# Causal mask of a grouped cross attention carried in the score contraction, with two key groups per contraction

## The edit

The contraction has 120 rows: 48 for two key groups (3 terms of 16 features), one for the padding, 15 and 48 rows for the causal mask with eight rows for the negated maxima between them. The queries carry 0/1 steps in the 63 mask rows and the keys one -1e30 each. The eight groups make four quarters. Q2 holds one element. The mask products are gone.

```diff
-QR = GD // 2
+NQ, QR = 4, GD // 4
 CR = 3 * QR
-KR = CR + 1
-MR = KR + NG
+X0 = 64
+XR = X0 + NG
+H = 64
+MR = XR + H - (X0 - CR)
...
-           "wqs": 16, "r15": 18.5, "r16": 20.4, "r17": 23.7, "r17b": 25.7, "mx0": 27.1, ...
-           "c": 32.9, "sm": 34.4, "s0": 34.5, ...
+           "wqs": 16, "r15": 18.5, "r16": 20.4, "rt0": 23.7, "rt1": 24.7, "rt2": 25.7, "rt3": 26.7, "mx0": 27.1, ...
+           "c": 32.9, "s0": 34.5, ...
...
-           "r17": 24.6, "r17b": 26.4, ...
+           "rt0": 24.6, "rt1": 25.5, "rt2": 26.4, "rt3": 27.2, ...
...
-    "POOL": {..., "kL": 29.5, ...
+    "POOL": {..., "kL": 21.3, ...
...
-        qN = two("qN", [P, HG * 2, 3, QR], f32r)
-        Q2_all = sb("Q2", [P, 2 * 2 * HG * P], f32r)
-        kN = two("kN", [P, 2, MR + 1], f32r)
+        qN = two("qN", [P, HG * NQ, XR], f32r)
+        Q2_all = sb("Q2", [P, NQ * HG * P], f32r)
+        kN = two("kN", [P, NQ, XR], f32r)
...
# POOL, kL
-                gp.tensor_copy(KL[0:MR, :]..., KA[b % 2][0:MR, :, 0:H]).then_inc(S["kl"], 1)
+                gp.tensor_tensor(KL[0:XR, :]..., KA[b % 2][0:XR, :, 0:H].bitcast(f32),
+                                 later[0:XR, :].unsqueeze(1).to_broadcast([XR, NG, H]), ALU.add).then_inc(S["kl"], 1)
...
# ACT
-            def q_rows(hf):
+            def q_rows(t):
                 def f(b):
-                    act.wait_ge(S["qT"], nth("qT", b, hf + 1))
-                    if hf == 0 and b >= 2:
-                        act.wait_ge(S["s"], nth("s", b - 2, 6))
-                    copy(Q2[b % 2][0:CR, hf, :, :, :], R_PS[b % 2][0:CR, :]...).then_inc(S["Q2"], 1)
+                    act.wait_ge(S["qT"], nth("qT", b, t + 1))
+                    if t == 0 and b >= 1:
+                        act.wait_ge(S["s"], nth("s", b - 1, 6))
+                    copy(Q2[0:XR, t, :, :, :], R_PS[b % 2][0:XR, :]...).then_inc(S["Q2"], 1)
...
-                for g in range(NG):
-                    hf = g // HG
-                    last = ac.activation(KA[b % 2][0:MR, g, :], o[0:MR, hf * P:(hf + 1) * P], ACT.Copy, scale=own8[0:MR, g:g + 1])
+                for n in range(2):
+                    last = ac.activation(KA[b % 2][0:XR, :, :].rearrange("p (t n) m -> p n t m", n=2)[:, n, :, :], o[0:XR, :].rearrange("p (t m) -> p t m", t=NQ),
+                                         ACT.Copy, scale=own2[0:XR, n:n + 1])
...
-                        last = copy(Q2[b % 2][CR:MR, :, half, 2 * pair:2 * pair + 2, :]..., ring_bank("c", b)[at:at + 1 + NG, 0:P]...[1 + NG, 2, P])
+                        last = copy(Q2[X0:XR, :, half, 2 * pair:2 * pair + 2, :]..., ring_bank("c", b)[at:at + NG, 0:P]...[NG, NQ, P])
...
# PE
-            def q_half(hf):
+            def q_quarter(n):
                 def f(b):
...
                     else:
-                        pe.wait_ge(S["Q2"], nth("Q2", b, 1))
+                        pe.wait_ge(S["Q2"], nth("Q2", b, n))
                     for h in range(HG):
-                        last = t.matmul(R_PS[b % 2][0:CR, h * P:(h + 1) * P], qN[b % 2][:, 2 * h + hf, :, :]..., identr[:, :], start=True, stop=True)
+                        last = t.matmul(R_PS[b % 2][0:XR, h * P:(h + 1) * P], qN[b % 2][:, NQ * h + n, :], identr[:, :], start=True, stop=True)
...
-                for hf in range(2):
-                    last = t.matmul(o[0:MR, hf * P:(hf + 1) * P], kN[b % 2][:, hf, 0:MR], identr[:, :], start=True, stop=True)
+                for n in range(NQ):
+                    last = t.matmul(o[0:XR, n * P:(n + 1) * P], kN[b % 2][:, n, :], identr[:, :], start=True, stop=True)
...
# PE, mx
-                        pe.wait_ge(S["Q2"], nth("Q2", b, 2))
-                    if pair < 2:
-                        t.matmul(o[:, :], queries(b, 1, pair), keys..., start=True, stop=False)
-                        last = t.matmul(...[:, :, H:], nident[:, :], causHr[:, :]..., start=False, stop=True)
-                    else:
-                        t.matmul(..., nident[:, :], causHr[:, :]..., start=True, stop=False)
-                        for n in range(2):
-                            last = t.matmul(..., queries(b, 0, n), keys[:, :, 0:H], start=False, stop=n == 1)
+                    if pair == 0:
+                        pe.wait_ge(S["Q2"], nth("Q2", b, 2 * hf + 2))
+                    if u == 2:
+                        pe.wait_ge(S["kl"], nth("kl", b))
+                    for n in range(2):
+                        quarter = 2 * hf + n
+                        if pair < 2:
+                            last = t.matmul(o[:, 2 * P * n:2 * P * (n + 1)], queries(quarter, 1, pair), KA[...2 * quarter:2 * quarter + 2, :]..., start=True, stop=True)
+                        else:
+                            for heads in range(2):
+                                last = t.matmul(o[:, P * (2 * heads + n):...], queries(quarter, 0, heads), KL[0:MR, P * quarter:P * (quarter + 1)], start=True, stop=True)
...
# PE, s
-                    if hf == 0:
-                        o = ring_bank(f"s{i}", b)
-                    else:
-                        o = masked(i, b)
+                    o = ring(f"s{i}", b)
...
-                            keys, queries = KA[b % 2][0:MR, HG * hf + 2 * kind + u, :], Q2[b % 2][0:MR, hf, 1, :, :]
+                            keys, queries = KA[b % 2][0:MR, HG * hf + 2 * kind + u, :], Q2[0:MR, 2 * hf + kind, 1, :, :]
```

More of the change, by code:

```diff
@@ L45 @@
 NDST = 8
-C1 = 3 * P + 4 * DC + NG
+C1 = 3 * P + 4 * DC + 2 + XR - CR + NQ * (XR - CR)
 C2 = P + NE + NE + NFULL + SLOTS + NE + 4 + TOP + NB + 1
@@ L135, in decoder_kernel @@
         at0 += 4 * DC
-        own8 = con[:, at0:at0 + NG]
+        own2, qcols = con[:, at0:at0 + 2], con[:, at0 + 2:at0 + 2 + XR - CR]
+        kcols = con[:, at0 + 2 + XR - CR:].rearrange("p (t c) -> p t c", t=NQ)
         cob = sb("cob", [P, C2])
@@ L145, in decoder_kernel @@
         iota_k, tok8 = cob[:, at0 + 4:at0 + 4 + TOP], cob[:, at0 + 4 + TOP:]
-        nident, identr, causalr, causTr = (sb(n, [P, P], f32r) for n in ("nident", "identr", "causalr", "causTr"))
-        causLr, causHr = sb("causLr", [P, H], f32r), sb("causHr", [P, H], f32r)
+        nident, identr, causalr = (sb(n, [P, P], f32r) for n in ("nident", "identr", "causalr"))
         strict16, base16, ones16, ones = sb("strict16", [P, P], bf16), sb("base16", [P, NE], bf16), sb("ones16", [P, P], bf16), sb("ones", [P, P])
@@ L173, in decoder_kernel @@
         prob, probT, oT_sb = (two(n, [P, P]) for n in ("prob", "probT", "oT_sb"))
-        qN = two("qN", [P, HG * 2, 3, QR], f32r)
-        Q2_all = sb("Q2", [P, 2 * 2 * HG * P], f32r)
-        Q2 = [Q2_all[:, p * 2 * HG * P:(p + 1) * 2 * HG * P].rearrange("p (f a h n) -> p f a h n", f=2, a=2, h=HG) for p in range(2)]
-        kN = two("kN", [P, 2, MR + 1], f32r)
+        qN = two("qN", [P, HG * NQ, XR], f32r)
+        qN3 = [q[:, :, 0:CR].rearrange("p a (t c) -> p a t c", t=3) for q in qN]
+        Q2_all = sb("Q2", [P, NQ * HG * P], f32r)
+        Q2 = Q2_all[:, :].rearrange("p (t a h n) -> p t a h n", t=NQ, a=2, h=HG)
+        kN = two("kN", [P, NQ, XR], f32r)
         kN3 = [k[:, :, 0:CR].rearrange("p f (t c) -> p f t c", t=3) for k in kN]
@@ L210, in decoder_kernel @@
         xblk = [u.rearrange("p (j d) -> p j d", j=2) for u in [pool_a[:, n * 2 * PITCH:(n + 1) * 2 * PITCH] for n in range(4)]
-                + [u[:, :, :, :].rearrange("p a t c -> p (a t c)")[:, 0:2 * PITCH].bitcast(f32) for u in qN]]
+                + [u[:, :, :].rearrange("p a c -> p (a c)")[:, 0:2 * PITCH].bitcast(f32) for u in qN]]
         flat, room = PT[:, :, :, :].rearrange("p s h n -> p (s h n)"), iter(range(0, 4096, 2 * NI))
@@ L349, in _ @@
                 if q == 4:
-                    sp.wait_ge(S["qT"], nth("qT", NB - 1, 2))
+                    sp.wait_ge(S["qT"], nth("qT", NB - 1, NQ))
                 if q >= FEED:
@@ L493, in mk @@
                 act.wait_ge(S["w_first"], 16)
-                for p in range(2):
-                    copy(Q2[p][CR:KR, :, :, :, :].rearrange("p f a h n -> p (f a h n)"), own8[CR:KR, 0:1].to_broadcast([1, 2 * HG * P]))
+                copy(Q2_all[X0:P, :].rearrange("p (r n) -> p r n", n=H), seen[X0:P, :].unsqueeze(1).to_broadcast([P - X0, 2 * NQ * HG, H]))
             def r7(b):
@@ L529, in r16 @@
                 act.wait_ge(S["rs2"], nth("rs2", b))
-                ac.activation(qN[b % 2][:, :, 0:2, :], R_PS[b % 2][:, 0:D].rearrange("p (a c) -> p a c", c=QR).unsqueeze(2).to_broadcast([P, HG * 2, 2, QR]),
+                ac.activation(qN3[b % 2][:, :, 0:2, :], R_PS[b % 2][:, 0:D].rearrange("p (a c) -> p a c", c=QR).unsqueeze(2).to_broadcast([P, HG * NQ, 2, QR]),
                               ACT.Copy, scale=rstd["ln2"][b % 2][:, :]).then_inc(S["qh"], 1)
-            def q_rows(hf):
+            def q_rows(t):
                 def f(b):
-                    act.wait_ge(S["qT"], nth("qT", b, hf + 1))
-                    if hf == 0 and b >= 2:
-                        act.wait_ge(S["s"], nth("s", b - 2, 6))
```

(68 more changed lines are left out.)

32 lines of the change are left out of this document (12 added, 20 removed), and 6 rows, old and new, of the table AT.

## The program it belongs to

```python
q = (Q @ w_q.T).reshape(B, S, G, HG, HD)     # G = 8, HG = 4, HD = 8
k = (K @ w_k.T).reshape(B, S, G, HD)
v = (V @ w_v.T).reshape(B, S, G, HD)
scores = jnp.einsum('bnghd,bmgd->bnghm', q, k) / scale
scores = jnp.where(pad, NEG_INF, scores)
scores = jnp.where(causal, scores, NEG_INF)
attn = jax.nn.softmax(scores, axis=-1)
out = jnp.einsum('bnghm,bmgd->bnghd', attn, v).reshape(B, S, D)
return out @ w_o.T + b_o
```

## Where the time went without the edit

| what | value |
|---|---|
| time, median of 3 runs | 534.81 us (533.56 to 535.74) |
| the profiled execution: time, span | 531.46 us, 529.0 us |
| PE busy | 471.4 us (89%), 3248 matmuls |
| DVE busy | 378.2 us (71%) |
| ACT busy | 317.8 us (60%) |
| POOL busy | 328.3 us (62%) |
| row maxima, L775, DVE | x64, 682 ns each |
| exponentials, L581, ACT | x96, 618 ns each |
| granted clock of PE | 0.98 of full speed |
| chain that ended last | PE 52%, DVE 20%, issue 7%, DMA 6%, SPq 6%, ACT 5% |

### Profiler output for the unedited kernel

How to read it: one execution, slowest core, us unless ns; L and a number is a source line. 1 busy time by engine, 2 the same in 40 slices (tenths; PEclk the granted TensorE clock), 3 DMA queues, 4 the chain that set the end, 5 groups by cost and what they waited for, 6 DMA issues and landing times.

```text
span 529.0 us, 13391 instructions
## 1 busy us (share of the span) xinstructions
PE 471.4 (89%) x3248; PEld 393.4 (74%) x3248; DVE 378.2 (71%) x1856; ACT 317.8 (60%) x869; POOL 328.3 (62%) x473
## 2 busy tenths in 40 slices
PE   4689999999999999999967899989899999999950
PEld 2568787778777778777746799867799999888830
DVE  4356877778877778877776676535355656998996
ACT  2477777777777878676734455545355655555530
POOL 4113166677766677766656767776476676676770
PEclk9999999999999999999999999999899999999985
DMA  6340447833222232222127668877565669999875
GB/s 201 118 139 22 153 150 221 233 127 112 86 90 102 91 102 102 83 90 72 72 97 233 195 221 280 281 254 225 145 191 152 206 199 319 356 345 340 273 236 185
DMA packets 52411, 93.85 MB, mean 177 GB/s; under 512 B 9990, under 2 KB 41262, under 8 KB 52146
## 3 DMA queue, kind: packets, MB, share of 16 engines
q1 hardware_dynamic: 35186, 43.77, 28.6%
q0 software_dynamic: 12240, 32.14, 16.4%
q10 hardware_dynamic: 4912, 17.09, 9.8%
HBM read 53.61 MB, written 43.41 MB: 183 GB/s over the span
## 4 chain that ended last, share of the span: by engine, by line
PE 52%; DVE 20%; issue 7%; DMA 6%; SPq 6%; ACT 5%; POOL 3%; POOLq 0%; ACTq 0%; DVEq 0%
PE bank L1386 11%; PE bank L1414 7%; DVE NM L775 7%; PE bank L1086 5%; PE bank L1253 4%; PE bank L1227 4%; DVE NM L777 4%; PE bank L1341 4%; PE bank L1266 3%; PE bank L1271 3%; SPq L348 2%; PE bank L1404 2%; SPq L356 2%; PE bank L1148 2%; DMA pool_a<-parts 2%
## 5 line engine op out<-in xcount | busy, mean ns | idle before, releaser
L462 POOL DMA_INDIRECT rows<-rowb,idx x112 | 110.9, 990 | 57.9 <-DVE rowb L875 29.6
L1386 PE MATMUL bank<-wgu_sb,PT 128*128 x572 | 108.0, 331 | 3.1 <-issue 2.9
L1386 PEld LDWEIGHTS bank<-wgu_sb,PT 128*128 128x128 f32 x572 | 92.1, 192 | 5.3 <-issue 4.7
L470 POOL DMA_INDIRECT parts<-PT,dst_all x72 | 72.4, 1005 | 33.8 <-issue 25.7
L487 ACT ACTIVATE PT<-bank 128x512 f32<-128x512 f32 (+1 forms) x108 | 63.9, 593 | 30.8 <-PE bank L1414 24.4
L1414 PE MATMUL bank<-wd_sb,VC 96*128 x286 | 76.5, 389 | 3.1 <-issue 1.1
L984 DVE SCALAR_TENSOR_TENSOR PT<-PT,bank 128x192 f32<-128x192 f32 x72 | 25.1, 349 | 55.0 <-ACT PT L615 55.0
L1414 PEld LDWEIGHTS bank<-wd_sb,VC 96*128 96x128 f32 x286 | 50.7, 190 | 14.2 <-issue 9.7
L581 ACT ACTIVATE PT<-bank 128x512 f32<-128x512 f32 x96 | 53.5, 618 | 4.8 <-PE bank L1253 4.7
L615 ACT ACTIVATE PT<-bank 128x192 f32<-128x192 f32 x72 | 23.8, 330 | 47.6 <-PE bank L1386 46.9
L487 ACT ACTIVATE Q<-bank 9x256 fp32r<-9x256 f32 (+1 forms) x96 | 42.5, 443 | 11.0 <-PE bank L1222 9.2
(11 more groups left out here) (270 smaller groups left out, 1155.0 us busy)
## 6 DMA issues: line engine op xcount, KB each, us to landing
pool_a<-rows SPq DMA_DIRECT2D x96, 148.5 KB
qN<-rows SPq DMA_DIRECT2D x47, 148.5 KB
wgu_sb<-wgu_d SPq DMA_DIRECT2D x8, 768.0 KB, 5.6
pool_a<-parts ACTq DMA_DIRECT2D x5, 896.0 KB, 8.0
KA<-parts ACTq DMA_DIRECT2D x5, 896.0 KB, 7.6
Q<-parts ACTq DMA_DIRECT2D x4, 896.0 KB
wd_sb<-wd_d SPq DMA_DIRECT2D x2, 1536.0 KB, 11.5
rows<-pad SPq DMA_DIRECT2D x18, 152.0 KB
```

Of the source, the lines that this page charges most:

```text
L462: gp.indirect_dma_start(out=rows, out_offset=bass.IndirectOffsetOnAxis(ap=idx[b % 2][:, k:k + 1], axis=0), in_=rowb[b % 2][:, :], in_offse ...
L470: gp.indirect_dma_start(out=parts, out_offset=bass.IndirectOffsetOnAxis(ap=dst[q % NDST][:, j:j + 1], axis=0), in_=yb[q % FEED][:, j, :], ...
L1386: last = t.matmul(GU_PS[q % 2][:, j * 2 * NI:(j + 1) * 2 * NI], xTb[q % 2][:, j, k * P:(k + 1) * P], wgu_sb[:, k, one_of(expert[i]), :].sq ...
```

## On the chip

Run time went up by 4.9%.

The changed kernel takes 561.78 us (median of 10 runs, 558.03 to 568.9) against 535.19 us before (10 runs, 533.56 to 536.54). The ratio is 1.049, with a 95% interval of 1.046 to 1.053: 26.6 us slower.

What follows compares the result with a forecast made beforehand. A loop through several engines, about 15.9 us per batch element, was taken to bound the attention stage. Rounds add 1.4 us, masks return 0.4: 1.0 us for 16 elements, 16 us, making 551; predicted 550 us, range 536 to 562.

Steps and rivals of the forecast that it cites:

- The direction: Whole kernel: the change makes it slower, chance 0.78; within 0.5% 0.07, faster 0.15.
- the main cause: Attention stage, before the first score product: four query-row rounds instead of two, up to 2.3 us, 1.4 us on the path.
- The term that was mis-sized: Attention stage, mask products: about 1.4 us removed from the chain per element, of which only about 0.4 us comes back.
- the wider copies of the maxima: ScalarE before the exponentials: four copies double to 512 elements, 375 to about 580 ns each, 0.8 us more.
- The cheaper key copies: ScalarE, under VectorE's reductions: eight copies of 383 ns become two, saving about 1 to 1.8 us off the path.
- The expert stage: Expert stage: untouched by the change.
- The strongest counter-case: Attention stage: TensorE's throughput sets the period, 0.7 us less per element, 523 us; chance of faster 0.15.

## Looking back

### Why the prediction was right, and where it was short

The kernel became 26.6 us slower, 561.8 us against 535.2. The forecast was 550 us, with a range of 536 to 562. The direction and the main cause were right. That the time still lies in the range, by 0.2 us, is partly luck: the forecast increase was 16 us, and a second cause that it put at nothing made up most of what was missing.

**The main cause, forecast rightly.** The query rows reach the score products through one PSUM bank in four rounds instead of two, each a transposition (about 0.5 us) and a ScalarE copy (0.59 us) that the next one waits for, and all four transpositions stand before the first score product. Of the 2.3 us of two added rounds the forecast took 1.4 us onto the path. The kernel before with nothing changed but four rounds took 551.4 us, 17.0 us more, and its steady period rose from 15.74 to 17.03 us: 1.3 us for each of 16 elements. That is some two thirds of the loss. The 1.3 us lie in the stretch from the qkv product to the first row-maximum reduction, which grew from 3.84 to 5.18 us. From the other side, the changed kernel with its stalled copies cured (below) had a period of 16.9 us, and with rounds three and four left out as well 15.5 us at full clock: 1.4 us. In both comparisons TensorE's busy time in that stretch grows by 1.1 to 1.25 us with the added transpositions, so how much of the price is their work and how much the waits is not separated.

**The cause that was not in the forecast.** The GpSimd step that builds the short key matrix turned from a copy of 0.62 us into an addition of 1.29 us and moved to an earlier place in the order. The forecast put it at nothing; it did not ask what stands beside that step in its new place. There it runs beside VectorE's copy of seven numbers in each partition, which rose from 0.17 to 1.20 us (median) and holds up the rotary products and all behind them; a small cast beside another GpSimd addition rose from 0.22 to 0.75 us. With both copies written as reductions over an axis of length 1, and GpSimd's work unchanged, they took 0.16 and 0.15 us, the steady period fell from 17.7 to 16.9 us and the time by 5.5 us, to 556.3. The kernel before with just this GpSimd operation lengthened and moved took 543.3 us, 8.8 more than its 534.4, and its period rose by 0.4 us; there only the copy of seven numbers stalled, the cast did not. The stalls and their cure bear out the Trainium skill, page "SBUF — State Buffer", section "Who interferes with whom": copies and casts can take the port pair that VectorE shares with GpSimd, the later of the two blocks until the other is done, and a reduction never contends.

The two alone, 17.0 and 8.8 us, add up to 25.8 of the 26.6 us. That they come so close is chance: in the run of the 8.8 us one period took 22.2 us instead of 16, at half clock, and curing both stalls in the changed kernel gave back 5.5 us. The steady periods give the cleaner sum: 1.3 us for the rounds and 0.8 for the stalls, less 0.1 for the masks (next paragraph), are 2.0, and the measured growth is 1.9 (15.74 to 17.67).

**The term that was mis-sized.** The forecast let 0.4 us of the 1.4 us of removed masks come back for each element, the rest being eaten by the wider copies of the maxima, which it put at 0.8 us. (1.4 less 0.8 is 0.6; nothing in its rows gives the 0.4.) That the copies grow from 0.38 to 0.59 us each and now set the start of the exponentials was right: from the transposition of the maxima to the next qkv product the changed kernel needs 7.9 us, 8.0 before, with TensorE busy for 6.9 us instead of 8.0. But what came back was about 0.1 us there. With the rounds and the stalls both taken out the period is 15.5 us at full clock, 0.2 us under the kernel before. Narrowing the copies as well left it at 15.45 us, so the wider copies are not what ate the rest; the chain of that last kernel runs through GpSimd's queue, which suggests that another engine stands right behind, but no run took work off it.

**What else was said.** The cheaper key copies (eight ScalarE instructions became two) were put off the path, and the reductions that cover them still run back to back for 3.8 us. The expert stage was called untouched: 244.6 us before, 245.8 after. The strongest counter-case, that TensorE's throughput sets the period, that its work falls by 0.7 us for each element and the time to 523 us, was wrong twice: TensorE's busy time is the same, 471 us, in both kernels, and the span still grew by 31 us. Its premise was near the truth for the kernel before, where TensorE is busy for 19.3 of 20 us in the middle of the attention; in the changed kernel it is busy for 103 of the 120 us from 140 to 260, and waits set the pace.

**What stays open.** How much of the changed kernel's own loss is clock isn't separated. From 35 to 300 us its granted clock is 0.99, so it is small there; in some of the variants it was lower (0.95 with the stalls cured, 0.92 with rounds three and four left out too), and what made it fall is not shown. A longer, late plain copy on GpSimd, to tell its length from its place, wasn't tried.

### What to carry to other kernels

Count what stands ahead of the first product: splitting one bank's contents into twice as many write, copy, write turns put 1.3 us on each period here. TensorE's total busy time does not tell it, for the removed masks took away elsewhere in the period what the added turns brought. Before a GpSimd elementwise operation is lengthened or moved, look which small VectorE copies and casts then stand beside it; where one lies on the path, a reduction over an axis of length 1 does the same copy without the stall (1.20 to 0.16 us). And work taken from an engine whose successors are not ready is not time saved: the masks were 1.4 us in the chain that set the pace, and 0.1 to 0.3 us came back.

### What the runs showed of the hardware

- A VectorE copy of 7 numbers for each partition took 1.20 us beside a GpSimd addition of 1.29 us, and in both timelines that are shown the two ended together (within 0.05 us); as a reduction it took 0.16 us beside the same addition.
- On GpSimd the same matrix cost 0.62 us as a copy (105 partitions by 512) and 1.28 us as an elementwise product of the same shape with a second operand; the addition on 72 partitions by 512 took 1.29 us. So the two-operand form took twice as long, and 72 or 105 partitions made no difference.
- TensorE's clock can turn the order of two kernels round. In the kernel before TensorE is busy for about 19.3 of 20 us through the middle of the attention and the granted clock is 1.00 (2.4 GHz) throughout. In the changed kernel with two of its four rounds and reductions for the small copies, the elements from about 130 to 250 us took 17.0 to 17.1 us instead of 15.5; in the one shown the clock is at 1.2 GHz for some 3.4 us, after 4 us in which TensorE was busy for 3.0. With the copies of the maxima narrowed the clock stayed up from 100 to 240 us, and the time was 531.3 us instead of 547.1. That the gaps were the reason is not shown: the changed kernel has 2 us with only 1.07 us of work in the same place, and kept its full clock.
